# Linear-attention block on eight cores: first tiles taken one by one, scores and context in the projections' rotation of PSUM banks

## The edit

- Beginning: only tiles 0 and 1 are turned before the first value matmuls; tiles 2 and 3 are turned between slices. v and y take tiles 0 and 1 slice by slice, k and q only tile 0; the other tiles follow whole. All eight banks are dealt out by tile.
- Each tile of the first four has its own norms, keys and queries, instead of two at a time; the first queries are turned before tile 5's input.
- Tile 4's turn does the attention of tile 0 alone, after its k and q; tiles 5, 6 and 7 do two each (1 and 2, 3 and 4, 5 and 6).
- Scores (four banks) and context (two) take their banks from one rotation of seven together with beta, projections and mix. Both halves of a tile's scores come in one group, and so do both halves of its context with the state update. The mask is four VectorE operations of 512 columns in place of two of 1024.
- Transfers: Wv no longer waits for the first x tile, the FFN weights have six staging slots in place of five and wait for the first of two sign operations, Wb goes ahead, bias goes to the SyncE queue, x tile 4 follows Wv. Wo waits for the first turned queries only. The zeroing of Spad moves from VectorE to GpSimd, and ScalarE has one small logarithm at the start.

```diff
-    if t < LEAD + 3:
-        return [2 * (t - LEAD), 2 * (t - LEAD) + 1]
+    if t == LEAD:
+        return [0]
+    if t < LEAD + 4:
+        u = t - LEAD - 1
+        return [2 * u + 1, 2 * u + 2]
...
     def turn(key, name, count):
-        add(key, rot[0] % 4, name, count)
+        add(key, rot[0] % 7, name, count)
...
+        def value_slice(di):
+            if di >= 4 and di - 2 < LEAD:
+                turn_x(di - 2)
+            pe.wait_ge(wv_landed[di], 16)
...
+        def scores(t):
+            pe.wait_ge(kT_landed[t % KS], turns(t, KS))
+            pe.wait_ge(qT_landed[t % KS], turns(t, KS))
+            for half in range(2):
+                into = [claim(("s", t, 2 * half)), claim(("s", t, 2 * half + 1))]
...
+        def context(t):
...
+            for half in range(2):
+                into = claim(("c", t, half))
+                pe.wait_ge(frees["masked"], 4 * t + 2 * half + 2)
...
-        group("k", Wk, 0)
-        group("k", Wk, 2)
-        group("q", Wq, 0)
-        group("q", Wq, 2)
...
+        slices("k", Wk, (0,), key_slice)
+        for t in range(1, LEAD):
+            project("k", Wk, t, 0)
+            project("k", Wk, t, 1)
+        slices("q", Wq, (0,), query_slice)
+        for t in range(1, LEAD):
+            project("q", Wq, t, 0)
+            project("q", Wq, t, 1)
+        t = LEAD
+        beta_logits(t)
+        project("k", Wk, t, 0)
+        project("k", Wk, t, 1)
+        project("q", Wq, t, 0)
+        project("q", Wq, t, 1)
+        scores(0)
+        project("v", Wv, t, 0)
+        project("v", Wv, t, 1)
+        context(0)
+        project("y", Wf, t, 0)
+        project("y", Wf, t, 1)
+        mix(0)
...
-        for t in range(LEAD + 3, NTL):
+        for t in range(LEAD + 4, NTL):
             beta_logits(t)
-            scores(t - 1, 0)
+            scores(t - 1)
             project("k", Wk, t, 0)
             project("k", Wk, t, 1)
-            context(t - 1, 0)
-            scores(t - 1, 1)
             project("q", Wq, t, 0)
+            context(t - 1)
             project("q", Wq, t, 1)
-            context(t - 1, 1)
             project("v", Wv, t, 0)
             project("v", Wv, t, 1)
...
-        def mask_scores(t, half):
-            v.wait_ge(sc_full, 2 * t + half + 1)
...
+        def mask_scores(t):
+            for i in range(4):
+                key = ("s", t, i)
+                v.wait_ge(bank_full, fill[key] + 1)
...
-        pool.wait_ge(x_landed[0], 16)
...
-                pool.wait_ge(sign_done, i - OS + 1)
+                pool.wait_ge(compared, i - OS + 1)
...
-        pool.wait_ge(kT_landed[3], 16)
+        pool.wait_ge(qT_landed[0], 16)
...
         turn_q(0)
-        turn_q(1)
         turn_x(LEAD + 1)
-        turn_q(2)
-        turn_q(3)
+        for t in range(1, LEAD):
+            turn_q(t)
```

More of the change, by code:

```diff
@@ L27 @@
 QS = 4
-OS = 5
+OS = 6
 CS = 2
@@ L51, in add, with first @@
         last[bank] = (name, count)
[L53 to L56, removed]
+    def first(kind, name, t):
+        for j in range(2):
+            add((kind, t, j), 2 * t + j, name, 2 * t + j + 1)
     rot = [0]
     def turn(key, name, count):
-        add(key, rot[0] % 4, name, count)
+        add(key, rot[0] % 7, name, count)
         rot[0] += 1
@@ L66, in pair @@
             turn((kind, t, j), name, 2 * t + j + 1)
+    add(("x", 0), 4, "x_turned", 1)
+    add(("x", 1), 5, "x_turned", 2)
+    add(("x", 2), 6, "x_turned", 3)
+    add(("x", 3), 7, "x_turned", 4)
     for t in range(LEAD):
[L69 to L72, removed]
+        first("v", "v_ev", t)
+    for t in range(2):
+        first("y", "y_ev", t)
     add(("b", 0), 7, "z_done", 1)
-    group("y", "y_ev", 2, 4)
@@ L75, in bank_tables, with score @@
[L75 to L78, removed]
+    for t in range(2, LEAD):
+        first("y", "y_ev", t)
+    for t in range(LEAD):
+        first("k", "kh_done", t)
+    for t in range(LEAD):
+        first("q", "qh_done", t)
+    def score(t):
+        for i in range(4):
+            turn(("s", t, i), "masked", 4 * t + i + 1)
+    def context(t):
+        for half in range(2):
+            turn(("c", t, half), "ctx_ev", 2 * t + half + 1)
@@ L79, in bank_tables @@
     for t in range(LEAD, ntl):
+        todo = attended(t, ntl)
         turn(("b", t), "z_done", t - LEAD + 2)
[L81 to L85, removed]
-            pair("y", "y_ev", t)
-            pair("w", "w_add", t)
-        else:
-            pair("y", "y_ev", t)
-            for a in attended(t, ntl):
-                pair("w", "w_add", a)
+        if t == LEAD:
+            pair("k", "kh_done", t)
+            pair("q", "qh_done", t)
+            score(0)
+            pair("v", "v_ev", t)
+            context(0)
+            pair("y", "y_ev", t)
+            pair("w", "w_add", 0)
+        elif len(todo) == 2:
+            score(todo[0])
+            pair("k", "kh_done", t)
+            turn(("q", t, 0), "qh_done", 2 * t + 1)
+            context(todo[0])
+            turn(("q", t, 1), "qh_done", 2 * t + 2)
+            pair("v", "v_ev", t)
+            score(todo[1])
+            pair("w", "w_add", todo[0])
+            context(todo[1])
+            pair("y", "y_ev", t)
+            pair("w", "w_add", todo[1])
+        else:
+            score(t - 1)
+            pair("k", "kh_done", t)
+            turn(("q", t, 0), "qh_done", 2 * t + 1)
+            context(t - 1)
+            turn(("q", t, 1), "qh_done", 2 * t + 2)
+            pair("v", "v_ev", t)
+            if t == ntl - 1:
+                pair("w", "w_add", t - 1)
+                score(t)
+                pair("y", "y_ev", t)
+                context(t)
+                pair("w", "w_add", t)
+            else:
+                pair("y", "y_ev", t)
+                pair("w", "w_add", t - 1)
@@ L156, in build_program @@
     pS = nc.alloc_psum_tensor("pS", [128, 512], F32)
[L157 to L161, removed]
+    pB = [nc.alloc_psum_tensor(f"pB{i}", [128, 512], F32) for i in range(7)]
+    banks = [p[:, :] for p in pB] + [pS[:, :]]
     fill, bank_of, before = bank_tables(NTL)
@@ L197, in build_program @@
     fk_done = new_sem("fk_done")
-    masked = new_sem("masked")
     doubled = new_sem("doubled")
+    spad_zero = new_sem("spad_zero")
     compared = new_sem("compared")
@@ L210, in build_program @@
     rq_done = new_sem("rq_done")
-    ctx_ev = new_sem("ctx_ev")
     spad_ev = new_sem("spad_ev")
-    frees = {n: new_sem(n) for n in ("x_turned", "z_done", "kh_done", "qh_done", "v_ev", "y_ev", "w_add")}
+    frees = {n: new_sem(n) for n in ("x_turned", "z_done", "kh_done", "qh_done", "v_ev", "y_ev", "w_add",
+                                      "masked", "ctx_ev")}
     def slot(buf, t, n, c0=0, c1=D):
@@ L250, in turn_x, with slices @@
             ins.then_inc(bank_full, 1)
[L252 to L261, removed]
+        def slices(kind, W, tiles, there=None):
             for di in range(NT):
-                weight_there(kind, t0, di)
-                for t in (t0, t0 + 1):
+                if there is not None:
+                    there(di)
+                for t in tiles:
                     for j in range(2):
@@ L276, in group, with ffn_slice, key_slice, query_slice @@
                             ins.then_inc(bank_full, 1)
+        def value_slice(di):
+            if di >= 4 and di - 2 < LEAD:
+                turn_x(di - 2)
+            pe.wait_ge(wv_landed[di], 16)
+        def ffn_slice(di):
+            pe.wait_ge(sign_done, di + 1)
+        def key_slice(di):
+            pe.wait_ge(wk_landed[di], 16)
+        def query_slice(di):
+            pe.wait_ge(wq_landed[di], 16)
         def first_betas():
@@ L314, in mix @@
                 ins.then_inc(bank_full, 1)
[L316 to L353, removed]
+        def scores(t):
[3 more added lines that the diff above has]
+                into = [claim(("s", t, 2 * half)), claim(("s", t, 2 * half + 1))]
+                for i in range(4):
+                    c0 = (t % KS) * D + (4 * half + i) * 128
@@ L354, in context @@
                     for h01 in range(2):
                         rows = slice(64 * h01, 64 * h01 + 64)
[L356 to L360, removed]
+                        ins = pe.matmul(into[h01][:, i * 128:(i + 1) * 128],
+                                        kT[rows, c0:c0 + 128], qT[rows, c0:c0 + 128], start=True, stop=True)
@@ new lines, in scores, with context @@
+                        if i == 3:
+                            ins.then_inc(bank_full, 1)
+        def context(t):
+            first = t % CH == 0
+            pe.wait_ge(frees["v_ev"], 2 * t + 2)
+            pe.wait_ge(state_zero, t // CH + 1)
+            if not first:
+                pe.wait_ge(spad_ev, t - t // CH)
+            for half in range(2):
+                into = claim(("c", t, half))
+                pe.wait_ge(frees["masked"], 4 * t + 2 * half + 2)
+                for i in range(4):
+                    p = 4 * half + i
+                    for h01 in range(2):
```

(187 more changed lines are left out.)

44 lines of the change are left out of this document (17 added, 27 removed).

## The computation

```python
xn = layernorm(x)
q, k, v = xn @ Wq, xn @ Wk, xn @ Wv          # per head of 64
beta = sigmoid(xn @ Wb + bb)
q, k = l2norm(q), l2norm(k)
scores = einsum('blhd,bthd->bhlt', q, k) * beta * tril(ones)
attn = einsum('bhlt,bthe->blhe', scores, v) @ Wo
w = (weights >= 0) * 2 - 1
ffn = clip(einsum('bsi,oi->bso', xn, w) * scale + bias, -100, 100)
out = x + attn + ffn
```

## The kernel as it stood

| what | before |
|---|---|
| median of three runs | 690.36 us |
| the profiled execution | 688.19 us |
| span of its slowest core | 686.6 us |
| spans of the eight cores | 675.6 to 686.6 us |
| TensorE busy | 646.4 us, 94% |
| VectorE busy | 434.2 us, 63% |
| ScalarE busy | 279.4 us, 41% |
| HBM read, written | 55.12 MB, 16.78 MB |
| chain of waits, share of TensorE | 85% |
| chain of waits, share of DMA | 8% |

### Profiler output for the unedited kernel

One profiled execution on the slowest core, in us unless ns is written; L12 is line 12 of the kernel. 1 busy time (PEld: TensorE's weight loads), 2 busy tenths in 40 slices (PEclk: granted clock), 3 DMA queues, 4 the chain that ended last, 5 costly groups with the idle time before them and its releaser, 6 DMA issues.

```text
span 686.6 us, 14138 instructions; the slowest of 8 cores (675.6 to 686.6 us)
## 1 busy us (share of the span) xinstructions
PE 646.4 (94%) x4832; PEld 312.4 (46%) x4832; DVE 434.2 (63%) x757; ACT 279.4 (41%) x628; POOL 51.1 (7%) x79
## 2 busy tenths in 40 slices
PE   2959966999999999999999999999999999999997
PEld 1424423444444444445444444444444444444443
DVE  6264874466567666666667666667666676666564
ACT  3202343244344444434444444444454434445431
POOL 4060010100000000000000000000000000000000
PEclk9989988999999999999999999999999999999999
DMA  8999999747676455755555656554655666444634
GB/s 193 242 200 177 111 129 164 148 102 149 123 138 122 106 130 123 132 123 116 111 111 119 138 124 131 103 128 117 109 122 124 139 123 110 113 103 94 108 78 108
DMA packets 118277, 88.26 MB, mean 129 GB/s; under 512 B 100544, under 2 KB 100544, under 8 KB 118208
## 3 DMA queue, kind: packets, MB, share of 16 engines
q1 hardware_dynamic: 106656, 57.70, 38.6%
q0 software_dynamic: 11552, 29.66, 25.5%
HBM read 55.12 MB, written 16.78 MB: 105 GB/s over the span
## 4 chain that ended last, share of the span: by engine, by line
PE 85%; DMA 8%; POOL 2%; SPq 2%; DVE 1%; ACT 1%; issue 1%; DVEq 0%; ACTq 0%; POOLq 0%
PE pB L299 56%; PE pB L311 16%; DMA Wk<-wk 3%; PE pCx L351 3%; DMA outt<-wfT 3%; PE pSc L330 3%; PE pCx L358 2%; SPq L868 2%; DMA xf<-x 1%; PE pB L272 1%; PE pS L368 1%; PE pSc L272 1%; PE pB L291 1%; POOL Wv L820 1%; POOL Wk L831 1%
## 5 line engine op out<-in xcount | busy, mean ns | idle before, releaser
L311 PE MATMUL pB<-Wo,ctxT 128*128 128x512 bf16 x512 | 116.8, 382 | 2.9 <-ACT ctxT L493 2.9
L472 ACT ACTIVATE sq<-pB 128x512 f32<-128x512 f32 x120 | 71.5, 598 | 102.4 <-PE pB L299 92.6
L299 PE MATMUL pB<-Wq,xnT 128*128 128x512 bf16 x448 | 104.2, 387 | 0.0
L299 PE MATMUL pB<-Wv,xnT 128*128 128x512 bf16 x448 | 101.5, 380 | 0.0
L299 PE MATMUL pB<-Wk,xnT 128*128 128x512 bf16 x448 | 101.5, 380 | 0.0
L299 PE MATMUL pB<-Wf,xnT 128*128 128x512 bf16 x448 | 101.5, 379 | 0.0
L621 DVE TENSOR_REDUCE ssk<-sq 128x8 f32<-128x512 f32 x64 | 43.4, 685 | 69.5 <-ACT sq L472 69.5
L663 DVE TENSOR_TENSOR sT<-pSc,mask 128x1024 bf16<-128x1024 f32 x64 | 78.1, 1220 | 2.2 <-PE pSc L330 2.2
L311 PEld LDWEIGHTS pB<-Wo,ctxT 128*128 128x128 bf16 x512 | 49.8, 98 | 63.3 <-issue 5.1
L688 DVE TENSOR_TENSOR outt<-outt,pB 128x512 f32<-128x512 f32 x64 | 44.0, 688 | 50.0 <-PE pB L311 49.8
L839 POOL DMA_DIRECT2D outt<-x x31 | 26.3, 848 | 550.4 <-DVE outt L688 550.4
(11 more groups left out here) (113 smaller groups left out, 619.5 us busy)
## 6 DMA issues: line engine op xcount, KB each, us to landing
xf<-x SPq DMA_DIRECT2D x32, 512.0 KB, 4.1
outt<-x POOLq DMA_DIRECT2D x31, 512.0 KB, 5.5
out<-outt SPq DMA_DIRECT2D x31, 512.0 KB, 2.7
outt<-wfT POOLq DMA_DIRECT2D x8, 512.0 KB, 18.3
Wv<-wv POOLq DMA_DIRECT2D x8, 256.0 KB, 10.3
Wk<-wk POOLq DMA_DIRECT2D x8, 256.0 KB, 19.2
Wq<-wq POOLq DMA_DIRECT2D x8, 256.0 KB, 28.5
Wo<-wo POOLq DMA_DIRECT2D x8, 256.0 KB, 8.2
```

What stands on the lines that cost most here:

```text
L299: ins = pe.matmul(b, slot(xnT, t, XTS, di * 128, di * 128 + 128), W[:, di * D + j * 512:di * D + j * 512 + 512], start=(di == 0), stop=(di ...
L311: ins = pe.matmul(b, slot(ctxT, t, CS, p * 128, p * 128 + 128), Wo[:, p * D + j * 512:p * D + j * 512 + 512], start=(p == 0), stop=(p == P ...
L472: act.activation(sq[:, (n % 2) * 512:(n % 2 + 1) * 512], bank(key), AF.Square).then_inc(sq_done, 1)
```

## Forecast, written ahead of the run

TensorE was taken to bound the kernel once the first tiles are through, so the change acts before about 140 us. 690.4 - 15.0 (waits) - 2 (clock) + 2 (new mask wait) = 675.4 us; predicted 675 us, range 666 to 684.

## Timing with the edit

Faster: a run takes 2.6% less time than it did.

The changed kernel takes 674.85 us (median of four runs, 669.59 to 679.02), against 691.97 us for the kernel before in the same comparison. The ratio is 0.9735 with a 95% interval of 0.9689 to 0.978, so it is faster by 15 to 22 us. In some executions the cores of one die run longer at a lower granted clock; all times and ratios here leave these out. The profiled execution took 675.27 us, and its slowest core spans 673.6 us.

The account below looks back on a forecast made before the run.

Parts of the forecast that it names:

- the early turns: From tile 4's keys at 86.36 us: the gain lies here, as tile 0's queries are turned first and projections precede context.
- the start: Up to the last slice of the key weights: transfers some 3 us earlier, 3.5 us more matmuls behind; counted as zero.
- the steady tiles: After the first tiles, TensorE busy for all of 400 to 500 us with unchanged matrix work: nothing to be had.
- three waits of TensorE: Around tile 4: 5.3 us for turned queries, 6.8 us for masked scores, 2.9 us for evicted context; 15.0 us removed.
- a higher clock: In 80 to 120 us: granted clock of 0.86 and 0.84 costs about 4 us; half credited, 2 us gained.
- The new wait for the first masks: Early attention: the first masks come behind tile 4's queries on VectorE; 2 us lost.
- the forecast's strongest rival: Some 27 later tiles each wait 0.7 us for a mask or eviction through seven shared banks; about 694 us; slower: 0.05.
- the key weights would come some 3 us earlier: In the stretch before tile 4: earlier issue of transfers brings the last key-weight slice some 3 us forward.

## Afterwards

### Why the prediction was right, and where only its sum was

The forecast was 675 us and the kernel took 674.85 us. The cause named for the early turns was right, but the sum came out in part by luck: that stretch and the start gave less than was put down for them, and the steady tiles, put down at nothing, made up for it.

**The main cause has two parts of similar size.** The first is the steady tiles, where TensorE is the limit: a tile takes 19.48 us in place of 19.81, 7.7 us over 23 tiles, because the scores, the context and the state update of a tile now come in one group each. With only this put back into halves from tile 8 on, and the seven banks kept, a tile takes 19.81 us again and the kernel's ratio to the one before goes from 0.9735 to 0.9823, about 6 us of 692 (the two intervals overlap; the tile time decides). The second is the turns of tiles 4 to 7, where the waits behind VectorE were: 101.5 us in place of 111.6. In the kernel before, a new order of the early attention and of two of VectorE's statistics alone made these turns 6.6 us shorter.

**That nothing was to be had in the steady tiles, a gain counted as 0, was the step that failed.** It was argued from TensorE being busy for all of 100 us at full clock with the same matrix work. But the busy time of overlapping matmuls is not the time they need. The order of the groups decides how often TensorE goes from 128 x 128 projections to 64-row scores or 64-column context and back. By the order of the program that is seven changes per tile in halves, one of them from context to scores, and four grouped; 0.33 us over three changes is about 0.11 us each, an estimate worked out from these tile times. The Trainium skill, in "TensorEngine Tiling (Array Packing)", section "Tiling Modes", says that a change of tiling mode drains the engine. The times agree with that: one tile's turn took 19.03 us grouped and 19.37 us in halves with the same matmuls, and a projection of 16 matmuls took 3.56 us before context and 3.45 to 3.47 us before another projection. The page gives no price, and whether each change or something else at the edge of such a group takes the time was not separated here.

**The waits behind the first tiles were right in kind and too large for most cores.** The forecast took off 15 us for three waits of TensorE, for masked scores, turned queries and evicted context, and 2 us for a higher clock, and put 2 us back for a new wait. On core 3, from which it read them, the three waits fell from 15.0 to 1.8 us, and the turns of tiles 4 to 7 became 14.1 us shorter. But core 3 had the longest turn of tile 4 in the kernel before, 42.8 us of 36.7 to 42.8, and at the median of the cores the four turns became 10.2 us shorter. The kernel before with only the order of the early attention changed (tile 0's alone in tile 4's turn, behind k and q, and VectorE's statistics of x tile 6 behind its masks) had these turns in 108.8 us, 2.9 us less. With tile 5's statistics and normalising moved ahead of the first keys as well, it was 105.05 us, 6.6 us less. The last 3.6 us are the distance from there to the changed kernel. It takes the three turns with two tiles' attention, of tiles 5, 6 and 7, in 25.2 to 25.6 us in place of 26.3 each, with the grouping and with a wait of 0.7 us for evicted context gone; that share is read from the traces and was not tried by itself.

The reason named for the 6.8 us wait for masks was incomplete. They were not only late because attention came early: VectorE goes through its work in order, and it waited 8.1 us for x tile 6, whose load was issued behind transposes of queries that held the queue for 10.5 us. With that load alone moved forward in the kernel before, tile 4's turn fell from 39.2 to 34.7 us and the ratio was 0.9944. In the changed kernel the masks stand ahead of that wait, which is 2.1 us there.

**The new wait for the first masks, put at 2 us, came as another one and larger.** The masks cost 0.3 us. The second half of the scores waits 3.5 us for a bank that holds tile 4's keys, which VectorE has not yet scaled, and the projection behind it took 5.3 us in place of 3.6, at a mean granted clock of 0.68, so about 5 us in all. This is a price of the shared rotation, and it is paid once: no later tile shows it, so the forecast's strongest rival, 0.7 us of waiting in each of some 27 later tiles, did not come about.

**The start, the time up to the key weights, was counted as zero and cost a little.** Tile 4 begins at 88.3 us in place of 85.0 (medians; on core 3 at 95.3 in place of 86.2). The other kernels that were run scatter: with the old beginning 86.0, 87.9 and 89.1 us, with the new one 89.2 and 90.3 us; putting x tiles 4 and 5 and the bias back behind the FFN weights made it 93.2 us. So the new beginning brought nothing, and probably cost 2 to 3 us. The forecast that the key weights would come some 3 us earlier was wrong. Their transfers stand behind those of the FFN weights on GpSimd, and the first was issued at 36.4 us in place of 36.9 (medians of the cores; 45.4 in place of 37.7 on core 3). TensorE waited for FFN weights and came to its first key matmuls at 60.7 us in place of 57.0 (67.6 in place of 58.1 on core 3). Which transfer is to blame stays open.

The sum by stages is 3.3 - 10.2 - 7.7 - 0.3 = -14.9 us on medians of cores in one execution each; the timed runs give 15 to 22 us less. On core 3 alone it is 9.1 - 14.1 - 7.7 - 0.3 = -13.0 us.

### What to carry to other kernels

A TensorE that is busy all the time can still be made faster: compare start-to-start times of the same group in different neighbourhoods, and put small matmuls of another shape together, so that the engine goes back and forth less often. Where an engine works in order, look at what stands just ahead of the instruction that others wait for; a tile's statistics, placed ahead of a mask or of the beta logits, held up TensorE, and in the turns of tiles 4 to 7 moving the load that such statistics wait for (4.5 us), or the statistics themselves on top of a new order of the early attention (3.7 us), was worth more than that new order alone (2.9 us). A turn that gets shorter than its inputs allow gives the time back in the next one, so judge a stretch by the sum of its turns.

### What was not expected of the hardware

The price of interleaving small matmuls of another shape with projections is not seen in idle time or in the busy share: both kernels show TensorE busy for 100.00 of 100 us, and a tile takes 19.81 us in one and 19.48 us in the other. A wait of 3 to 4 us in the turns of tiles 4 and 5 was also followed by slower work: 16 matmuls of a projection took 5.3 us after the changed kernel's wait for keys, at a mean granted clock of 0.68, and 6.45 us, at 0.55, after the waits for banks in the run with tile 0's scores put first, where they take 3.6 us at 1.00 elsewhere (0.50 is the lower of the two levels, 1.00 the upper).
